# Attention outputs made already transposed, with probabilities normalised before their transposition

**Profiler page.** The page is one execution under the profiler, slowest core; times in us unless marked ns, Lnnn a source line. Parts: engine busy times, 40 slices in busy tenths (PEclk is TensorE's granted clock), DMA queues, the critical chain, the costliest instruction groups (busy, mean ns, idle before and its releaser), DMA issues.

```text
span 450.4 us, 10269 instructions
## 1 busy us (share of the span) xinstructions
PE 434.4 (96%) x3895; PEld 382.8 (85%) x3895; DVE 291.9 (65%) x521; ACT 228.9 (51%) x643; POOL 206.2 (46%) x165
## 2 busy tenths in 40 slices
PE   7999988999999999999999999997999999999996
PEld 6887777889889889889888988886888888888885
DVE  3979555667567578478477475766965456666654
ACT  3452745455566456647456556556563343443421
POOL 0069997555456356365374452521332424334400
PEclk9799999999999999999999999999969999999999
DMA  8911520340330330330240031006020544342112
GB/s 239 355 59 36 119 100 2 89 131 0 89 128 0 87 128 0 81 135 0 41 155 20 10 79 42 1 3 189 22 71 15 130 118 129 81 125 85 48 47 93
DMA packets 15195, 36.95 MB, mean 82 GB/s; under 512 B 2368, under 2 KB 6912, under 8 KB 14720
## 3 DMA queue, kind: packets, MB, share of 16 engines
q1 hardware_dynamic: 15024, 36.59, 28.2%
q10 hardware_dynamic: 144, 0.00, 0.0%
HBM read 27.63 MB, written 1.08 MB: 64 GB/s over the span
## 4 chain that ended last, share of the span: by engine, by line
PE 83%; DVE 6%; DMA 4%; POOL 3%; ACT 1%; issue 1%; SPq 1%; DVEq 0%; POOLq 0%
PE bank L1160 54%; PE bank L1419 8%; PE bank L1320 6%; PE bank L1348 6%; PE bank L1331 3%; PE bank L1360 2%; DMA w_raw<-in_w_qkv 1%; DMA w_raw<-in_w_up 1%; DMA x_sb<-in_x 1%; PE bank L1447 1%; POOL w_lo L282 1%; PE bank L1178 1%; DVE res L879 1%; PE bank L1169 1%; DVE o_lo L1008 1%
## 5 line engine op out<-in xcount | busy, mean ns | idle before, releaser
L1160 PE MATMUL bank<-hi_t,w_hi 128*128 128x512 f32 x240 | 98.2, 409 | 2.2 <-DVE rot_b L871 1.0
L1160 PE MATMUL bank<-lo_t,w_hi 128*128 128x512 f32 x240 | 95.3, 397 | 0.0
L1160 PE MATMUL bank<-hi_t,w_lo 128*128 128x512 f32 x240 | 94.6, 394 | 0.0
L282 POOL TENSOR_TENSOR w_lo<-w_raw,w_hi 128x512 fp32r<-128x512 f32 x23 | 30.1, 1311 | 78.6 <-ACT w_hi L609 52.6
L710 ACT ACTIVATE probs<-probs,neg_max 128x128 f32<-128x128 f32 x128 | 49.7, 396 | 28.8 <-DVE neg_max L999 28.8
L1160 PEld LDWEIGHTS bank<-hi_t,w_hi 128*128 128x128 f32 x240 | 46.0, 192 | 11.5 <-DVE rot_b L871 1.4
L1160 PEld LDWEIGHTS bank<-hi_t,w_lo 128*128 128x128 f32 x240 | 45.8, 191 | 10.3
L1160 PEld LDWEIGHTS bank<-lo_t,w_hi 128*128 128x128 f32 x240 | 46.1, 192 | 6.7
L529 POOL TENSOR_TENSOR w_lo<-w_raw,w_hi 128x512 fp32r<-128x512 f32 x14 | 18.6, 1328 | 63.6 <-ACT w_hi L690 63.6
L1160 PE MATMUL bank<-wo_hi,o_hi 128*128 128x256 f32 x128 | 37.6, 294 | 3.2 <-DVE o_lo L1008 3.1
L996 DVE TENSOR_TENSOR probs<-bank,mask_sb 128x512 f32<-128x512 f32 x32 | 22.0, 686 | 27.1 <-PE bank L1320 27.1
(11 more groups left out here) (145 smaller groups left out, 1145.8 us busy)
## 6 DMA issues: line engine op xcount, KB each, us to landing
w_raw<-in_w_qkv SPq DMA_DIRECT2D x8, 768.0 KB, 4.9
v_off<-v_sb SPq DMA_DIRECT2D x7, 512.0 KB, 5.9
w_raw<-in_w_up SPq DMA_DIRECT2D x14, 256.0 KB, 4.3
lora_raw<-in_lora_pairs SPq DMA_DIRECT2D x9, 384.0 KB, 3.5
v_off<-v_sb SPq DMA_DIRECT2D x7, 448.0 KB, 4.0
x_sb<-gates SPq DMA_DIRECT2D x10, 256.0 KB, 3.9
wo_raw<-in_w_o SPq DMA_DIRECT2D x8, 256.0 KB, 5.0
wo_raw<-in_w_down SPq DMA_DIRECT2D x14, 128.0 KB, 4.1
```

The costliest lines, as they stand in the source:

```text
L282: eng.tensor_tensor(out=w_lo[:, slot, :, cols], in0=w_raw[:, slot, :, cols], in1=w_hi[:, slot, :, cols].bitcast(f32), op=ALU.subtract) \
L1160: last = pe.matmul(dst, lhs(a, at), rhs(b, at), start=n == 1, stop=n == 3 * len(contraction), **more)
```

**Timings so far.**

| what | value |
|---|---|
| time, two runs | 451.81 and 453.74 us, median 452.77 |
| the profiled execution: its own time, its span | 452.24 us, 450.4 us |
| TensorE busy / weight loads busy | 434.4 us (96%) / 382.8 us (85%) |
| VectorE, ScalarE, GpSimd busy | 291.9 us (65%), 228.9 us (51%), 206.2 us (46%) |
| chain that ended last: TensorE's share | 83% of the span |
| of it line 1348 (O), line 1331 (T), line 1360 (X) | 6%, 3%, 2% |
| mean granted TensorE clock | 0.985 |

**Computes.**

```python
# T = 1024 positions, D = 256, H = 16 heads of DH = 128, WIN = 64
Q, K, V = (h @ W.T + h @ A.T @ Bm.T / 16 for q, k, v)     # then rotary positions on Q, K
valid = (j <= i) & (j >= i - WIN + 1)
scores = einsum('bhqd,bhkd->bhqk', Q, K) / sqrt(DH)
attn = softmax(scores + mask, axis=-1)
out = einsum('bhqk,bhkd->bhqd', attn, V)
out = out.transpose(0, 2, 1, 3).reshape(b, l, H * DH)
x = x + ga * (residual + out @ wo.T + out @ oA.T @ oB.T / 16)
# then layer norm and the mixture of experts (not touched)
```

**Change tried.** In O the values become the stationary operand (128 columns) and 64 columns of transposed probabilities move past them, so that the output comes out transposed, over the whole width of the array. The transposition X on TensorE and the tile `o_norm` are gone; ScalarE's X reads the result of O. The scaling by 1 / sum moves to the probabilities, between E and T (entry D, in place, on ScalarE; on VectorE in the last pair). The lists of the step and of the last two pairs are put in a new order; the tails' lists are left out here, but for the note that they change in the same way.

```diff
-PE_STEP = [("S", 0), ("Q", 0), ("Q", 1), ("V", 0), ("Q", 2), ("T", 0), ("T", 1), ("G", 0),
-           ("Q", 3), ("O", 0), ("O", 1), ("S", 1), ("V", 1), ("P", 0), ("Q", 4), ("X", 0),
-           ("X", 1), ("G", 1), ("Q", 5), ("T", 2), ("W", 0), ("W", 1), ("V", 2), ("T", 3),
-           ("Q", 6), ("O", 2), ("O", 3), ("V", 3), ("X", 2), ("X", 3), ("G", 2), ("Q", 7),
-           ("W", 2), ("W", 3)]
+PE_STEP = [("S", 0), ("Q", 0), ("Q", 1), ("V", 0), ("Q", 2), ("G", 0), ("Q", 3), ("T", 0),
+           ("T", 1), ("S", 1), ("V", 1), ("O", 0), ("O", 1), ("P", 0), ("Q", 4), ("G", 1), ("Q", 5),
+           ("W", 0), ("W", 1), ("T", 2), ("T", 3), ("V", 2), ("Q", 6), ("O", 2), ("O", 3),
+           ("V", 3), ("G", 2), ("Q", 7), ("W", 2), ("W", 3)]
-ACT_STEP = [("A", 0), ("E", 0), ("E", 1), ("V", 0), ("T", 0), ("T", 1), ("GH", 0), ("O", 0), ("O", 1),
-            ("V", 1), ("E", 2), ("X", 0), ("X", 1), ("E", 3), ("PH", 0), ("GH", 1), ("T", 2),
-            ("V", 2), ("T", 3), ("O", 2), ("O", 3), ("V", 3), ("X", 2), ("X", 3), ("GH", 2),
+ACT_STEP = [("A", 0), ("E", 0), ("E", 1), ("V", 0), ("D", 0), ("D", 1), ("GH", 0), ("T", 0), ("T", 1),
+            ("V", 1), ("E", 2), ("X", 0), ("X", 1), ("E", 3), ("PH", 0), ("D", 2), ("D", 3),
+            ("GH", 1), ("T", 2), ("T", 3), ("V", 2), ("X", 2), ("X", 3), ("V", 3), ("GH", 2),
             ("GR", 0)]
...
+                    if kind == "D":
+                        act.wait_ge(exped, unit + 1)
+                        act.wait_ge(summed, unit + 1)
+                        for b in range(4):
+                            last = act.activation(probs[:, n % 2, b * 128:b * 128 + 128],
+                                                  probs[:, n % 2, b * 128:b * 128 + 128],
+                                                  ACT.Identity, scale=row_inv[:, n % 2, b:b + 1])
+                        last.then_inc(p_scaled, 1)
...
-                    if kind == "O":
+                    if kind == "X":
                         act.wait_ge(o_ready, unit + 1)
-                        act.wait_ge(summed, unit + 1)
-                        result = UNIT_BANK[n]
-                        for b in range(4):
-                            last = act.activation(o_norm[:, n % 2, b * 128:b * 128 + 128],
-                                                  result[:, b * 128:b * 128 + 128], ACT.Identity,
-                                                  scale=row_inv[:, n % 2, b:b + 1])
-                        last.then_inc(o_kept, 1)
...
                     if kind == "T":
-                        pe.wait_ge(exped, unit + 1)
...
+                        pe.wait_ge(p_scaled, unit + 3)
...
                             for c, source in enumerate((v_off, v_sb)):
                                 q0 = b * 128 + 64 * c
                                 last = pe.matmul(
-                                    result[64 * c:64 * c + 64, b * 128:b * 128 + 128],
-                                    probs_t[:, n % 2, q0:q0 + 64],
+                                    result[:, q0:q0 + 64],
                                     source[:, slot, group * 4 + b, head * 128:head * 128 + 128],
-                                    start=True, stop=True)
+                                    probs_t[:, n % 2, q0:q0 + 64], start=True, stop=True)
                         last.then_inc(o_ready, 1)
-                    if kind == "X":
-                        pe.wait_ge(o_kept, unit + 3)
-                        if n % 2 == 0:
-
-                            pe.wait_ge(w_ready, unit + 1)
-                        for b in range(4):
-                            last = pe.transpose(UNIT_BANK[n][:, b * 128:b * 128 + 128],
-                                                o_norm[:, n % 2, b * 128:b * 128 + 128],
-                                                id_sb[:, :])
-                        last.then_inc(o_turned, 1)
```

More of the change, by code:

```diff
@@ L24 @@
 RMS_EPS = 1e-6
-PE_STEP = [("S", 0), ("Q", 0), ("Q", 1), ("V", 0), ("Q", 2), ("T", 0), ("T", 1), ("G", 0),
[4 rows of a table removed]
-ACT_STEP = [("A", 0), ("E", 0), ("E", 1), ("V", 0), ("T", 0), ("T", 1), ("GH", 0), ("O", 0), ("O", 1),
-            ("V", 1), ("E", 2), ("X", 0), ("X", 1), ("E", 3), ("PH", 0), ("GH", 1), ("T", 2),
-            ("V", 2), ("T", 3), ("O", 2), ("O", 3), ("V", 3), ("X", 2), ("X", 3), ("GH", 2),
+PE_STEP = [("S", 0), ("Q", 0), ("Q", 1), ("V", 0), ("Q", 2), ("G", 0), ("Q", 3), ("T", 0),
[3 rows of a table added]
+ACT_STEP = [("A", 0), ("E", 0), ("E", 1), ("V", 0), ("D", 0), ("D", 1), ("GH", 0), ("T", 0), ("T", 1),
+            ("V", 1), ("E", 2), ("X", 0), ("X", 1), ("E", 3), ("PH", 0), ("D", 2), ("D", 3),
+            ("GH", 1), ("T", 2), ("T", 3), ("V", 2), ("X", 2), ("X", 3), ("V", 3), ("GH", 2),
             ("GR", 0)]
-DVE_STEP = [("M", 0), ("M", 1), ("QA", 0), ("QA", 1), ("QA", 2), ("G", 0), ("N", 0), ("N", 1),
[2 rows of a table removed]
+DVE_STEP = [("M", 0), ("M", 1), ("QA", 0), ("N", 0), ("QA", 1), ("N", 1), ("QA", 2), ("G", 0),
[2 rows of a table added]
             ("G", 2), ("QA", 7), ("W", 2), ("W", 3)]
@@ L47 @@
              ("GL", 2), ("QB", 7), ("GT", 0)]
-PE_TAIL = [(0, "S", 0), (0, "Q", 0), (0, "Q", 1), (0, "V", 0), (0, "T", 0), (0, "Q", 2),
[8 rows of a table removed]
-ACT_TAIL = [(0, "A", 0), (0, "E", 0), (0, "E", 1), (0, "V", 0), (0, "T", 0), (0, "T", 1),
[6 rows of a table removed]
-DVE_TAIL = [(0, "M", 0), (0, "M", 1), (0, "QA", 0), (0, "QA", 1), (0, "N", 0), (0, "N", 1),
[6 rows of a table removed]
+PE_TAIL = [(0, "S", 0), (0, "Q", 0), (0, "Q", 1), (0, "V", 0), (0, "Q", 2), (0, "V", 1),
[7 rows of a table added]
+ACT_TAIL = [(0, "A", 0), (0, "E", 0), (0, "E", 1), (0, "V", 0), (0, "D", 0), (0, "D", 1),
[6 rows of a table added]
+DVE_TAIL = [(0, "M", 0), (0, "M", 1), (0, "QA", 0), (0, "N", 0), (0, "QA", 1), (0, "N", 1),
[6 rows of a table added]
             (1, "ZN", 0), (1, "XL", 2), (1, "XL", 3), (1, "ZI", 1), (1, "ZI", 0), (1, "ZL", 0),
@@ L133, in build @@
         probs_t = sb("probs_t", [128, 2, 512])
-        o_norm = sb("o_norm", [128, 2, 512])
         o_hi = sb("o_hi", [128, 2, 512], f32r)
@@ L224, in build @@
         p_turned, p_kept, summed = sem("p_turned"), sem("p_kept"), sem("summed")
-        o_ready, o_kept, o_turned = sem("o_ready"), sem("o_kept"), sem("o_turned")
+        p_scaled, o_ready = sem("p_scaled"), sem("o_ready")
         oh_kept, ol_kept, w_ready, w_added = (
@@ L580, in _ @@
                 act.sem_inc(kept, 1)
-            act.sem_inc(o_kept, 2)
+            act.sem_inc(p_scaled, 2)
             def split_lora_hi(n, used):
@@ L718, in step @@
                             .then_inc(p_kept, 1)
-                    if kind == "O":
+                    if kind == "X":
                         act.wait_ge(o_ready, unit + 1)
-                        act.wait_ge(summed, unit + 1)
-                        result = UNIT_BANK[n]
-                        for b in range(4):
-                            last = act.activation(o_norm[:, n % 2, b * 128:b * 128 + 128],
-                                                  result[:, b * 128:b * 128 + 128], ACT.Identity,
-                                                  scale=row_inv[:, n % 2, b:b + 1])
-                        last.then_inc(o_kept, 1)
-                    if kind == "X":
-                        act.wait_ge(o_turned, unit + 1)
+                        if n % 2 == 0:
+                            act.wait_ge(w_ready, unit + 1)
                         act.activation(o_hi[:, n % 2], UNIT_BANK[n][:, :], ACT.Copy) \
@@ L733, in step @@
                         hi_of_up(n, 16)
+                    if kind == "R":
+                        act.activation(small[:, 84:85], id_sb[:, 0:1], ACT.Sqrt)
                     if kind == "ZR":
@@ L1003, in step @@
                         dve.wait_ge(exped, unit + 1)
-                        dve.wait_ge(o_kept, unit + 1)
+                        dve.wait_ge(p_scaled, unit + 1)
                         dve.reciprocal(row_inv[:, n % 2], row_sum[:, n % 2]).then_inc(summed, 1)
@@ L1026, in step @@
                         normalise_after(n)
-                    if kind == "OS":
-                        dve.wait_ge(o_ready, unit + 1)
+                    if kind == "D":
                         dve.wait_ge(summed, unit + 1)
+                        view = probs[:, n % 2].rearrange("p (b k) -> p b k", b=4)
                         dve.tensor_tensor(
-                            out=o_norm[:, n % 2].rearrange("p (b d) -> p b d", b=4),
-                            in0=UNIT_BANK[n][:, :].rearrange("p (b d) -> p b d", b=4),
+                            out=view, in0=view,
                             in1=row_inv[:, n % 2].rearrange("p (b o) -> p b o", o=1)
-                            .broadcast_to([128, 4, 128]), op=ALU.mult).then_inc(o_kept, 1)
+                            .broadcast_to([128, 4, 128]), op=ALU.mult).then_inc(p_scaled, 1)
                     if kind == "ZI":
@@ L1328, in step @@
                     if kind == "T":
```

(7 more changed lines are left out.)

**Outcome.** The edit cost 2.5% of the run time.

The changed kernel takes 462.88 us (461.29 and 464.46) against 452.77 us: a ratio of 1.0248, 95% interval 1.0204 to 1.0293. It is slower by about 10 us.

The account below looks back on a forecast made before the run. The prediction took TensorE's own work to bound the steps. It summed plus 8 us for O and X, minus 3 us for the shorter chain and plus 2 us of waits at T to +7 us, 460 us; forecast 459.5 us, range 451 to 467.

Parts of the forecast that it names:

- What a pass of O costs: In O after the change: 32 passes for two units at 107 ns each, however few columns move, 3.4 us.
- The size of the exchange: O and X on TensorE: about 2.9 us before, 3.4 us after for two units; 0.5 us more, 8 us over 16 pairs.
- The estimate for going in and out of the split array: Around O before the change: switching costs some 0.2 to 0.3 us more for two units.
- X's removal as a gain by itself: On TensorE: removing X's eight transpositions for two units saves about 0.8 to 0.9 us.
- What is given back at the end, 3 us: From O to W, mainly in the last pairs: the shorter chain removes most of 3.1 us waited for o_lo, minus 3 us.
- New waits at T, 2 us: At T: the scaling, now between the exponential and T, adds 2 us of waits, with some 7 us of fills.
- The way to the other side: In O: loads hide, a pass costs only its 64 moving columns, end near 434 us; faster by over 2% had 0.10.

**Why the prediction was right in its sum, and where its steps missed.**

The forecast was 459.5 us, within 451 to 467; measured were 462.88 us, a ratio of 1.0248 (1.0204 to 1.0293). It took a time within 2% for the likeliest, with a chance of 0.60; what came, slower by over 2%, had 0.30. Its sum added 6.7 us, and the kernel lost about 10. The main cause of the loss is the form of O. With that form alone put into the kernel before, it took 470.9 us, a ratio of 1.0466; with that form alone put back in the changed kernel, it took 444.35 us, a ratio of 0.9841. So the new form costs about 4% (1.0248 / 0.9841 = 1.041 in the new order), and the rest of the change, with X gone, gives 1.6% back. The run with O's form put back leaves the output untransposed, so it prices the parts and is no kernel to use.

**What a pass of O costs.** The forecast priced each of the 32 passes for two units at 107 ns, from a line with one moving column and 128 stationary ones, and said that half the moving columns gain nothing. That was right. A pass took 110 ns; in the chain of waits the block for two units went from 1.90 to 3.52 us. With 32 moving columns in place of 64 the 32 passes still took 3.48 us, as they do with 64 by their starts (152.40 to 155.88 us). The price read from that line was a little low: in the trace its first two starts are 30 ns apart and the others about 112 ns, so 107 ns is a mean over unlike distances. What was lost is the working of two column halves at once: 32 records in 1.90 us before, 32 records in 3.52 us after. The Trainium skill, page "TensorE: Matmul & The Clock Gate", section "LDWEIGHTS (loading the stationary operand)", puts a load at the number of stationary columns over 1.2, in ns. That is 107 ns for 128 columns, and the traces are near it: passes with 128 stationary columns and 1, 32 or 64 moving ones stood 109 to 112 ns apart at a granted clock of 1.00. That the load is what sets this distance is inferred; no run changed the stationary columns alone.

**The size of the exchange.** Here the forecast was somewhat too mild. It put the loss from O and X at 0.5 us for two units (2.9 us before, 3.4 us after), 8 us in all. By the starts of one step, O and X took 5.38 us before and O 6.98 us after: 0.80 us for two units, 13 us in 16 such pairs. Part of this came back around them. With the new form of O alone in the kernel before, O grew by 3.30 us a step and the step by only 3.10 us, so the split array had cost 0.20 us a step outside O. With X alone left out, the low-rank products, one of which stands behind X, took 1.04 us a step in place of 1.19. That leaves about 0.6 us for two units, 10 us in all. The estimate for going in and out of the split array, 0.2 to 0.3 us for two units, was about right: 0.1 us stood outside the old block, and some 0.15 us inside its 1.90 us, since 16 pairs of passes 109 ns apart make only 1.74 us. The Trainium skill, page "TensorEngine Tiling (Array Packing)", section "Key Properties", says that a change of the tiling mode drains TensorE. The trace of the kernel before is in keeping with it: ahead of one split block the weight loader stood idle for 0.36 us, behind it for 0.17 us. Its first load in the block and its first load behind it (start, duration, operation, and in brackets the idle time before):

```profile
146.69 0.13 PEld L1348 LDWEIGHTS bank<-v_off,probs_t 128*64 128x64 f32 x1 [0.36 <-issue]
...
148.59 0.19 PEld L1160 LDWEIGHTS bank<-w_hi,hi_t 128*128 128x128 f32 x1 [0.17 <-issue]
```

**X's removal as a gain by itself.** The forecast counted X's 0.8 to 0.9 us as free once removed, because TensorE was busy for all of a 33 us stretch. That step was wrong as argued. With X alone left out of the kernel before, the step stayed at 35.60 us and the kernel took 455.98 us, with 18.0 us of TensorE's waits on o_lo where there had been 3.1 us. With X left out and the new form of O, in the old order, it took 477.07 us and waited 17.1 us for o_lo. X had filled a time in which W was not ready: o_lo came late on VectorE, behind a fold and a rotation. With the rest of the change (the new order, and the scaling moved away from between O and W) it was otherwise: there, with X absent and the old form of O, the step was 34.22 us, 1.33 us less than before. So the gain came, but from X's removal together with these, and not for the reason given. Which of the two it needs, the order or the move of the scaling, no run separates, and none has the new order with X still in it. VectorE's list in the changed kernel makes o_lo ahead of the rotation that it stood behind before.

**What is given back at the end, 3 us.** The 3.1 us of waits for o_lo in the attention did go. But 1.4 us for copied probabilities and 1.2 us for the shifted values came in their place. TensorE's idle time in the whole (span less busy time) fell from 16.0 to 14.1 us, so about 2 us were left.

**New waits at T, 2 us.** Right in kind, too small in size. The starts of T are stretched by 0.55 us in a step, which would be 4.4 us over eight steps. In one step of the trace the second unit's scaling ended at 149.02 us, and TensorE, idle for 0.15 us, went on with T at 149.08 us. With the scaling left out the step fell by 0.4 us, 3 us over eight steps. That run's total time was too uncertain to show it.

**The way to the other side.** The forecast's rival, that the loads hide and a pass costs only its moving columns, with an end at 434 us, is refuted by the 3.48 us of the block with half the columns.

The parts roughly add up. Steps in the middle cost 1.46 us more each, which would be 11.7 us for eight such steps; the span grew by 9.1 us. The kernel's last block of O starts 13.2 us later than before, the expert part's first transposition 12.3 us later. The last 3.2 us of that are made good behind it, where the kernel before ran at a granted clock of 0.62 for 9 us; the changed kernel had paid a like amount earlier, in its first step.

**What to carry to other kernels.**

Where few columns move per stationary load (here up to 64), count passes, each with its load, and not moving columns. Here swapping the operands removed a transposition of 0.87 us, and paid for it with 1.6 us, as two column halves no longer worked at once. Before counting the removal of work on a full engine as a gain, look at the wait right behind it: a busy engine may be filling the time of another chain, and then the removal only turns into waiting. A bundle of changes may hold a gain and a larger loss: here the same order and scaling with the old form of O, its output left untransposed, ran at 0.984 of the time before.

**What the runs showed of the hardware that was not expected.**

With half the moving columns in O and nothing else changed, the kernel took 476.62 us in place of some 463: the mean granted clock of the profiled execution was 0.949 against 0.985. It fell to 0.67 and 0.76 in two stretches of 6 us in the middle of a step, where TensorE was busy for 6.00 us of each 6, and had been ahead of them at full clock. In the kernels before and after, by contrast, the granted clock of the middle steps was 1.00. A full TensorE by the busy column was no guard against the lower clock here.

What TensorE did before the clock fell can be read from that trace. Twelve blocks of O start in it between 100 and 315 us, and the clock fell six times in this time, each time near the end of one of these blocks or just behind it. So it was with the block that starts at 177.09 us (table by stretches, columns as above):

```profile
177.10:179.90 2.80, 2.80 (x28) 2.80 (x27) 1.25 (x2) 2.61 (x10) 1.31 (x2) 1.00 0.00 0
181.00:186.00 5.00, 5.00 (x16) 4.13 (x16) 3.30 (x7) 2.77 (x10) 2.50 (x2) 0.50 0.00 0
```

A granted clock of 0.50 is the lower of the two levels, 1.2 in place of 2.4 GHz; the 0.67 and 0.76 are means over both. In the changed kernel, with 64 columns, these blocks passed at 1.00. The passes with half the columns are thus the likely occasion; why six of the blocks brought the clock down and six did not, these runs do not settle.
